# A unified attention-and-convolution kernel: twelve packed fold passes instead of eighteen, and two changes of order between TensorE and ScalarE

**Profile.** The page is one execution under the profiler, slowest core; times in us unless marked ns, Lnnn a source line. Parts: engine busy times, 40 slices in busy tenths (PEclk is TensorE's granted clock), DMA queues, the critical chain, the costliest instruction groups (busy, mean ns, idle before and its releaser), DMA issues.

```text
span 7535.9 us, 194810 instructions
## 1 busy us (share of the span) xinstructions
PE 7230.5 (96%) x55664; PEld 3252.1 (43%) x55664; DVE 4834.3 (64%) x9715; ACT 3866.0 (51%) x7471; POOL 1476.7 (20%) x1750
## 2 busy tenths in 40 slices
PE   2799989999999999999999999999999999899999
PEld 1544434444444444444444444444444433343333
DVE  3477757777777777777777777777777777322222
ACT  0146656666666666666666566666666666400000
POOL 0311112222222222222222222222222101110000
PEclk9789989999999999999999999999999999999999
DMA  3112223232323223232323232323232222321100
GB/s 75 57 58 67 64 57 83 72 83 72 82 74 80 75 75 82 69 83 71 83 68 83 72 83 73 83 71 83 73 82 73 74 56 67 60 47 19 33 18 5
DMA packets 531131, 506.13 MB, mean 67 GB/s; under 512 B 294804, under 2 KB 412255, under 8 KB 529786
## 3 DMA queue, kind: packets, MB, share of 16 engines
q1 hardware_dynamic: 530154, 493.82, 25.3%
HBM read 352.98 MB, written 138.28 MB: 65 GB/s over the span
## 4 chain that ended last, share of the span: by engine, by line
PE 93%; DVE 2%; issue 2%; ACT 1%; DMA 1%; SPq 1%; POOL 0%; ACTq 0%; DVEq 0%; POOLq 0%
PE wsum L888 20%; PE score L877 20%; PE two L869 19%; PE score L1044 9%; PE aux L800 6%; PE aux L838 5%; PE aux L821 4%; PE aux L768 2%; PE two L1030 1%; PE two L1053 1%; PE aux L778 1%; ACT Pt L1123 1%; PE aux L810 1%; PE wsum L1037 1%; DVE mxs L1343 1%
## 5 line engine op out<-in xcount | busy, mean ns | idle before, releaser
L1343 DVE TENSOR_REDUCE mxs<-two 128x1 f32<-128x512 f32 x6144 | 4037.9, 686 | 1638.7 <-PE two L869 1519.3
L1123 ACT ACTIVATE Pt<-score 128x512 f32<-128x512 f32 x6144 | 3456.1, 597 | 2161.1 <-PE score L877 2138.6
L877 PE MATMUL score<-Q,K 111*128 111x512 bf16 x6144 | 2354.2, 384 | 53.2 <-ACT Pt L1123 18.0
L869 PE MATMUL two<-K,Q 108*128 108x512 bf16 x6144 | 2359.5, 384 | 29.3 <-DVE mxs L1343 12.2
L888 PE MATMUL wsum<-Pt,Vh 128*32 128x256 f32 x24576 | 1650.0, 386 | 0.1
L869 PEld LDWEIGHTS two<-K,Q 108*128 108x128 bf16 x6144 | 619.2, 101 | 1151.6 <-DVE mxs L1343 612.6
L877 PEld LDWEIGHTS score<-Q,K 111*128 111x128 bf16 x6144 | 597.4, 97 | 1137.4 <-ACT Pt L1123 947.0
L888 PEld LDWEIGHTS wsum<-Pt,Vh 128*32 128x32 f32 x24576 | 642.2, 109 | 768.1 <-issue 362.6
L1530 POOL COPY Vh<-Vall 128x144 f32 (+1 forms) x384 | 118.0, 307 | 3145.0 <-PE wsum L888 3144.1
L1044 PE MATMUL score<-Vall,w2s 96*128 (+1 forms) x1536 | 674.0, 595 | 0.0
L1477 DVE TENSOR_TENSOR Pt<-score,D 128x512 f32<-128x512 f32 x256 | 177.1, 692 | 675.3 <-PE score L1044 642.8
(11 more groups left out here) (143 smaller groups left out, 3782.1 us busy)
## 6 DMA issues: line engine op xcount, KB each, us to landing
qkp<-parts SPq DMA_DIRECT2D x192, 384.0 KB, 3.4
wc<-wc_all SPq DMA_DIRECT2D x87, 486.0 KB, 4.0
Q<-qkp SPq DMA_DIRECT2D x384, 108.0 KB
K<-qkp SPq DMA_DIRECT2D x384, 108.0 KB
OPc<-o_pad SPq DMA_DIRECT2D x48, 742.5 KB
Rb<-rden_pad SPq DMA_DIRECT2D x192, 185.6 KB
o_pad<-On SPq DMA_DIRECT2D x1536, 20.6 KB
Q<-qkp SPq DMA_DIRECT2D x384, 72.0 KB
```

What stands on the lines that cost most here:

```text
L869: mm(p1_bank(k, par, alone), Q6[0:PROD, par, tile], K6[0:PROD, par, s * SPAN + i * BANK:s * SPAN + (i + 1) * BANK], start=True, stop=True) ...
L877: mm(score[i][:, :], K6[:, par, tile], Q6[:, par, s * SPAN + i * BANK:s * SPAN + (i + 1) * BANK], start=True, stop=True).then_inc(p2_ready, 1)
L1123: act.activation(Pt[:, kt % 4, i * BANK:(i + 1) * BANK], score[i][:, :], ACT.Exp, scale=SCALE).then_inc(exp_done, 1)
L1343: dve.tensor_reduce(mxs[:, s // 2, i, (s % 2) * 8 + q:(s % 2) * 8 + q + 1], p1_bank(2 * (8 * s + q) + i, par, alone), AX_X, ALU.max).then_ ...
```

**Starting point.**

- median of 3 runs: 7539.19 us (7529.84 to 7540.78)
- the profiled execution: 7538.59 us, span 7535.9 us, granted TensorE clock 0.986
- TensorE matmul busy: 96%
- VectorE, ScalarE, GpSimd busy: 64%, 51%, 20%
- chain that ended last: PE 93%; the fold (L838) 5%
- DMA: all queues: 506.13 MB, 67 GB/s

**Task.**

```python
t = x                                             # (4, 32, 64, 64), after a group norm
for wr, br, wqkv, we, be in three_layers:
    cols = unfold(t)                              # 3x3 patches: (4, 288, 4096)
    cols = emha(layernorm(cols), wr, br, wqkv, we, be) + cols
    t = fold(cols)                                # 9 shifted images of 32 channels, added
x = x + x + elu(conv3x3(t)) ...                   # then a second block of per-pixel kernels

def emha(x, ...):                                 # E = 144, 8 heads of 18, 4 spans of 1024 tokens
    xr = wr @ x + br
    q, k, v = wqkv @ xr
    attn = softmax(q.k * SCALE)                   # 1024 x 1024 per head and span
    o = attn @ v
    return we @ o + be                            # 144 -> 288 = 9 taps x 32 channels
```

**Patch.** It does three things. (1) The fold: 40 rows of the second half of the heads are put under the 80 rows of the first half, with the bias row last (121 rows), which gives 9 passes; the other 40 rows stand three times one under another, each shifted by one pixel, so that one pass serves three horizontal taps (120 rows, 3 passes). Instead of 10 loads of a piece there are 22, and instead of 3 loads of its weights 12. GpSimd multiplies 120 partitions instead of 80, with 64 instead of 66 columns in the second plane. (2) For the second half of the odd tiles, the matmul for the exponentials goes in front of the one for the maxima. (3) ScalarE writes the high part of the last 128 keys between its two exponentials of tile 21, not behind tile 20.

```diff
@@ -53,7 +53,12 @@
-FOLDS = (0, 5, 10, 14, 18)
+ODD = NR // 2
+WIDE_K, TALL_K = NR + ODD + 1, 3 * ODD
+PLANE = (2 * ROWS + 2) * PAD
+FOLDS = (0, 3, 6, 9, 12)
 VRING = CHUNKS + LEAD
...
@@ -533,12 +538,26 @@
                 rows = bass.ds(row, 2 * ROWS + 2)
-                sp.dma_start(OPc[0:NR, :, :, :], o_pad[(p // PAIRS) % 2, 0:NR, :, rows, :]).then_inc(post_in, 16)
-                sp.dma_start(OPc[NR:FR, :, :, :], o_pad[(p // PAIRS) % 2, NR:FR, :, rows, :]).then_inc(post_in, 16)
-                for h in range(HEADS // 2):
-                    sp.dma_start(Rb[HR * h:HR * h + HR, :, :, :],
-                                 rden_pad[(p // PAIRS) % 2, h:h + 1, :, rows, :]
-                                 .to_broadcast([HR, 2, 2 * ROWS + 2, PAD])).then_inc(post_in, 16)
+                flat = row * PAD
+                o_img, r_img = o_pad[(p // PAIRS) % 2], rden_pad[(p // PAIRS) % 2]
+                sp.dma_start(OPc[0:NR, 0, :, :], o_img[0:NR, 0, rows, :]).then_inc(post_in, 16)
+                sp.dma_start(OPc[NR:NR + ODD, 0, :, :], o_img[0:ODD, 1, rows, :]).then_inc(post_in, 16)
+                sp.dma_start(OPc[NR + ODD:WIDE_K, 0, :, :], o_img[NR:FR, 0, rows, :]).then_inc(post_in, 16)
+                for h in range(6):
+                    sp.dma_start(Rb[HR * h:HR * h + HR, 0, :, :],
+                                 r_img[h % 4:h % 4 + 1, h // 4, rows, :]
+                                 .to_broadcast([HR, 2 * ROWS + 2, PAD])).then_inc(post_in, 16)
+                for jj in range(TAPS):
+                    shift = TAPS - 1 - jj
+                    n = PLANE - shift
+                    sp.dma_start(OPc[ODD * jj:ODD * jj + ODD, 1, :, :].rearrange("p y x -> p (y x)")[:, 0:n],
+                                 o_img[ODD:NR, 1, :, :].rearrange("p y x -> p (y x)")[:, bass.ds(flat + shift, n)]
+                                 ).then_inc(post_in, 16)
+                    for h in range(2):
+                        to = ODD * jj + HR * h
+                        sp.dma_start(Rb[to:to + HR, 1, :, :].rearrange("p y x -> p (y x)")[:, 0:n],
+                                     r_img[h + 2:h + 3, 1, :, :].rearrange("p y x -> p (y x)")
+                                     [:, bass.ds(flat + shift, n)].to_broadcast([HR, n])).then_inc(post_in, 16)
                 for j in range(4):
...
@@ -547,9 +566,14 @@
                 L = p // (PAIRS * B)
-                sp.dma_start(wes[0:NR, :], we[L, 0:NR, :]).then_inc(we_in, 16)
-                sp.dma_start(wes[NR:FR, 0:9 * C], be_all[L]).then_inc(we_in, 16)
-                sp.dma_start(wes[NR:FR, 9 * C:18 * C], we[L, NR:FR, 9 * C:18 * C]).then_inc(we_in, 16)
+                sp.dma_start(wes[0:NR, 0:9 * C], we[L, 0:NR, 0:9 * C]).then_inc(we_in, 16)
+                sp.dma_start(wes[NR:NR + ODD, 0:9 * C], we[L, 0:ODD, 9 * C:18 * C]).then_inc(we_in, 16)
+                sp.dma_start(wes[NR + ODD:WIDE_K, 0:9 * C], be_all[L]).then_inc(we_in, 16)
+                for jj in range(TAPS):
+                    for i in range(TAPS):
+                        tap = 9 + TAPS * i + jj
+                        sp.dma_start(wes[ODD * jj:ODD * jj + ODD, (9 + i) * C:(10 + i) * C],
+                                     we[L, ODD:NR, tap * C:tap * C + C]).then_inc(we_in, 16)
...
@@ -827,16 +851,17 @@
                 if part == 0:
-                    pe.wait_ge(we_in, START + 48 * loads)
+                    pe.wait_ge(we_in, START + 192 * loads)
                     pe.wait_ge(norm_done, START + p + 1)
                     pe.wait_ge(vt_used, START + turned)
                     pe.wait_ge(new_ready, START + p)
-                for tap in range(FOLDS[part], FOLDS[part + 1]):
-                    a, i, jj = tap // 9, tap % 9 // 3, tap % 3
+                for k in range(FOLDS[part], FOLDS[part + 1]):
+                    i, x = (k // 3, 2 - k % 3) if k < 9 else (k - 9, 0)
+                    a, rows = (0, WIDE_K) if k < 9 else (1, TALL_K)
                     for j in range(4):
                         y = 4 * j + 2 - i
-                        last = mm(aux[0][32 * j:32 * j + 32, 0:4 * IMG], wes[:, tap * 32:(tap + 1) * 32],
-                                  OPc[:, a, y:y + 4, 2 - jj:2 - jj + IMG], start=(tap == 0), stop=(tap == 17))
+                        last = mm(aux[0][32 * j:32 * j + 32, 0:4 * IMG], wes[0:rows, k * C:k * C + C],
+                                  OPc[0:rows, a, y:y + 4, x:x + IMG], start=(k == 0), stop=(k == 11))
                 if part == 3:
...
@@ -951,9 +976,13 @@
                         for half in range(2):
-                            if nxt:
+                            behind = half == 1 and i % 2 == 1
+                            if nxt and not behind:
                                 p1(n + 1, 1 - par, s, i, half, second=first)
                             p2(n, par, s, i, half)
+                            if nxt and behind:
+                                p1(n + 1, 1 - par, s, i, half, second=first)
                             if half == 0 and i % 2 and i >= 3:
...
@@ -1177,6 +1206,8 @@
                             take_o(n - (0 if s else 1), (s - 1) % SPLIT)
+                        if pre and q == 21:
+                            high_part(g, 2)
                         exps(n, s, i, 1)
...
@@ -1190,8 +1221,8 @@
                                 take_rstd(g, aux[1][:, :])
-                            if q in (14, 18, 20):
-                                high_part(g, (14, 18, 20).index(q))
+                            if q in (14, 18):
+                                high_part(g, (14, 18).index(q))
                             if q == 19:
...
@@ -1541,12 +1572,13 @@
-                pool.wait_ge(post_in, START + 160 * (p + 1))
+                pool.wait_ge(post_in, START + 352 * (p + 1))
                 pool.nop(nofuse=True)
                 for a in range(2):
                     for y in range(0, 2 * ROWS + 2, 6):
-                        last = pool.tensor_tensor(OPc[0:NR, a, y:y + 6, :], OPc[0:NR, a, y:y + 6, :],
-                                                  Rb[:, a, y:y + 6, :], ALU.mult)
+                        at = slice(0, PAD if a == 0 else IMG)
+                        last = pool.tensor_tensor(OPc[0:NR + ODD, a, y:y + 6, at], OPc[0:NR + ODD, a, y:y + 6, at],
+                                                  Rb[:, a, y:y + 6, at], ALU.mult)
                 last.then_inc(norm_done, 1)
             pool.wait_ge(setup_dve, SETUP)
...
```

More of the change, by code:

```diff
@@ L160, in preact_block @@
         bes = sb("bes", [32, 9 * C])
-        wes = sb("wes", [FR, 2 * 9 * 32])
+        wes = sb("wes", [WIDE_K, 2 * 9 * 32])
         imgA = sb("imgA", [P, 2 * BANK])
@@ L199, in preact_block @@
         On = sb("On", [P, 2, QB // IMG, PAD])
-        OPc = sb("OPc", [FR, 2, 2 * ROWS + 2, PAD])
-        Rb = sb("Rb", [NR, 2, 2 * ROWS + 2, PAD])
+        OPc = sb("OPc", [WIDE_K, 2, 2 * ROWS + 2, PAD])
+        Rb = sb("Rb", [NR + ODD, 2, 2 * ROWS + 2, PAD])
         tq = sb("tq", [P, 4, PAD])
@@ L396, in _ @@
                              .rearrange("p (a m) -> p a m", a=2), wqkv[L]).then_inc(wload, 16)
-                sp.dma_start(wes[:, :], we[L]).then_inc(wload, 16)
+                sp.dma_start(wes[0:FR, :], we[L]).then_inc(wload, 16)
                 sp.dma_start(col[0:EK, 0:2], br[L]).then_inc(wload, 16)
@@ L606, in step @@
                     if post and par == 0 and s == 1:
-                        sp.wait_ge(post_in, START + 160 * (p + 1))
+                        sp.wait_ge(post_in, START + 352 * (p + 1))
                         sp.nop(nofuse=True)
@@ L751, in _ @@
                     last = mm(misc[0:32, P:P + 9 * C], bv[:, a:a + 1].to_broadcast([FR, 32]),
-                              wes[:, a * 9 * C:(a + 1) * 9 * C], start=(a == 0), stop=(a == 1))
+                              wes[0:FR, a * 9 * C:(a + 1) * 9 * C], start=(a == 0), stop=(a == 1))
                 last.then_inc(wprep_pe, 1)
```

**Forecast.** TensorE was taken to bound the kernel in the 96 steps, with VectorE and ScalarE waiting for it. Terms -140, -150, -15 and +80 sum to about -225 us: 7310 us forecast, between 7190 and 7470.

**Effect.** Slower: a run takes 2.3% more time than it did.

The kernel after took 7706.02 us (median of 4 runs, 7696.59 to 7716.21) against 7536.85 us before (median of 4): ratio 1.0226, 95% interval 1.0207 to 1.0245. It is slower by 169 us; 7310 us was forecast.

The account below looks back on a forecast made before the run.

Parts of the forecast that it names:

- The added issuing of SyncE, put at +80 us: 21 more issues take SyncE 7 to 9 us; TensorE stalls 1 to 3 us in most of 43 piece-loading steps: +80 us.
- The prediction's way to the other side: Each added SyncE issue costs 0.63 us, copies land behind larger loads: 9 us stall in 43 steps, +390 us, 7620 us; slower 0.12.
- The fold, put at -140 us, all on the path: Each of 48 pieces loses six passes, 24 TensorE matmuls, 2.9 us, all on the path: -140 us.
- That more rows would not lengthen one: In the fold, a matmul of 121 rows was taken to cost what one of 81 rows does.
- The order of the two scores, put at -150 us: Exponentials' score first saves about 0.2 of 3.11 us in eight of sixteen tile pairs: 1.6 us a step, 96 steps, -150 us.
- The copy inside tile 21, put at -15 us: ScalarE's copy of the high part, moved inside tile 21, was perhaps worth -15 us.

**Why the prediction was wrong.**

*The added issuing of SyncE, put at +80 us.* This is the step that failed, and it is the main cause of the measured outcome: the 21 more DMA issues stand in SyncE's program ahead of small transfers that TensorE and ScalarE soon need, and putting these transfers first gained 277 us. Two things were wrong. First, only one reader of that queue was looked at. The copies of the maxima, needed at tile 16 of the 32 tiles of a step, cost TensorE 2.2 us in each step that loads a piece, within the 1 to 3 us foreseen. The larger stall was not in the sum at all: the store of the sums stands a few entries further back, ScalarE cannot reuse its buffer before that store has landed, and in the step read from the trace it waited 4.57 us at tile 18, TensorE 3.70 us behind it; tiles 19 to 21 grew by 5.19 us. Second, the delay of the copies was put at 7 to 9 us; they were issued 9.5 us later in the mean, 10.25 in the step read. With the gain of the orders inside it, the step that loads a piece became 7.71 us longer. The prediction's way to the other side had the issuing in it and 7620 us, but by another account: 0.63 us for each added issue and copies that land behind the larger loads, with a stall of 9 us. An added issue cost 0.45 us (9.5 us for 21), the copies landed 1.2 us after their issue, and the store of the sums was not in that account either.

*That it is the issuing was shown by two runs.* 21 loads of 5 KB added to the kernel before, in that place, made it 326 us slower. With the new kernel's loads left as they are, but issued behind the copies of the maxima and the store of the sums, it took 7429.4 us instead of 7706.0, and was then 1.4% faster than before. The Trainium skill, "DMA: Bandwidth & Descriptors", section "Issuing engines are not separate DMA queues", says that the time the sequencer takes to initiate a DMA is usually small relative to the DMA itself. One issue is small here too, 0.47 us on SyncE, where the store of the sums landed 3.1 us after its last issue; it was the sum of the issues in program order, not the moving of bytes, that cost.

*Not all of the loss is these two waits.* Where the step that loads a piece ends and the next begins (tile 31), TensorE paused for 0.94 us in the mean in the kernel after and for 1.97 us with the packed fold alone; with the 21 loads added to the old fold it did not. So this comes with the packed fold's program and not with the issuing. In the trace's records of the DMA queue of kind "instruction" (queue 8, 16 KB each), one transfer ends 2.07 to 2.59 us before the first matmul for the exponentials of every even step from 12 to 84, in all three kernels with the packed fold; in the three with the old one the last ends 3.57 to 5.98 us before it. That points to the loading of TensorE's program, whose loop the change made shorter. No run separates it, so this cause is argued and not shown.

*The fold, put at -140 us, all on the path.* The matmuls cost what they should: 40 records of the old fold took 2.42 us, and 24 of the new one 1.49 to 1.54 us where nothing paused. That more rows would not lengthen one was right, 385 ns against 384. The Trainium skill, "TensorE: Matmul & The Clock Gate", section "Step-by-step: what each phase is for", tells of a matmul as a stream in which one column enters in each cycle, and names no cost of the rows; of the rows the trace agrees, since groups of four of the fold's matmuls start 0.22 us apart with 81 rows and with 121. But the four tiles that fold gave back only 2.37 us a piece instead of 2.9 in the kernel after, and 2.1 us is the difference between the kernel with the small transfers first and the one with the orders alone. The first of them, tile 1, is the one that gives less (0.52 us of 0.97; 0.63 without step 10, where TensorE waited 29.8 us instead of 24.9 for GpSimd's first product): in some steps TensorE paused inside the fold, waiting for nothing that the profile shows. With the fold's loads out of the way the whole fold was worth 40 us (7469.7 to 7429.4). Timeline of the kernel with the small transfers first, one tile 1 with its pause:

```profile
2206.61 0.61 PE L864 MATMUL aux<-OPc,wes 121*32 121x256 f32 x5
2207.78 1.49 PE L864 MATMUL aux<-OPc,wes 121*32 121x256 f32 x19 [0.56 <-issue]
```

The seven pauses of this kind in that kernel end 1.3 to 1.5 us after a transfer of kind "instruction" has ended. What causes this pause, and what is left of 1.04 us in the odd steps (0.46 at tile 21, 0.41 at tile 31), stays open; no run separates them.

*The order of the two scores, put at -150 us, eight pairs of tiles a step at 0.2 us.* The mechanism was right, its size less than half: with the two orders alone the kernel gained 68 us. In a plain pair after, the wait for the exponential that had been 0.20 us is gone: matmuls start 0.22 us apart up to the third one of those for the exponentials. But the matmul for the maxima, now 0.22 us later, began to wait for VectorE (0.30 us, 0.08 of it waiting), and the last one for the exponentials starts 0.33 us after it, 0.11 of it waiting for ScalarE. Timeline, TensorE and its weight loads:

```profile
3061.95 0.38 PE L894 MATMUL two<-K,Q 108*128 108x512 bf16 x1
3062.17 0.38 PE L902 MATMUL score<-Q,K 111*128 111x512 bf16 x1
3062.46 0.10 PEld L894 LDWEIGHTS two<-K,Q 108*128 108x128 bf16 x1 [0.22 <-DVE mxs L1374]
3062.47 0.39 PE L894 MATMUL two<-K,Q 108*128 108x512 bf16 x1
3062.80 0.10 PEld L902 LDWEIGHTS score<-Q,K 111*128 111x128 bf16 x1 [0.24 <-ACT Pt L1152]
3062.80 0.39 PE L902 MATMUL score<-Q,K 111*128 111x512 bf16 x1
```

The pair is 3.05 us against 3.11: 0.06 us gained, not 0.2. A gain of 0.2 us came at three tiles with a projection behind them (14, 18 and 24), and none at three others that have one too (10, 16 and 22); why these three is open. The next bounds, VectorE's maxima and ScalarE's exponentials, stood a tenth of a microsecond behind the wait that was taken away, and the sum took the whole shift as won.

*The copy inside tile 21, put at -15 us.* In every kernel that has the two orders, tile 21 is 0.24 us longer in even steps and tile 20, which the copy left, 0.16 us shorter; no run has this copy alone, so its share is open, but a gain is not seen.

**What to carry to other kernels.**

Before adding DMAs to an engine that issues for everyone, list what stands behind them in its program and when each of those is needed, and not only the nearest one: here the nearest cost 2.2 us and the next one 5.2. Twelve passes instead of eighteen bought 2.4 us of TensorE with 10 us of another engine's program; the same loads, placed behind two small groups of transfers, cost 1 us in each step that loads a piece. When one wait is shortened, the gain ends at the next bound, so read how far the other two engines are behind it.

**What the runs showed of the hardware.**

A stall of TensorE can cost more than its own length. In the kernel after, TensorE had stood 3.70 us from 3035.94 on; the granted clock from 3038.7 to 3045.5 was 0.50, the lower of the two levels (1.2 instead of 2.4 GHz), and consecutive matmuls of 512 columns were 0.43 us apart there instead of 0.22. Busy us of TensorE, its weight loads, VectorE, ScalarE and GpSimd in three stretches; the granted clock is the number after them:

```profile
3020.00:3038.70 18.70, 13.84 (x121) 6.09 (x119) 11.64 (x23) 8.23 (x15) 8.28 (x9) 1.00 0.26 66
3038.70:3045.50 6.80, 5.86 (x29) 1.99 (x33) 2.92 (x7) 4.19 (x9) 1.24 (x2) 0.50 0.23 74
3045.50:3060.00 14.50, 14.47 (x120) 7.42 (x112) 9.94 (x17) 10.10 (x22) 5.37 (x8) 1.00 0.14 46
```

The mean granted clock of the whole execution fell from 0.986 to 0.969, and rose to 0.983 when the stall was taken away with the fold left in. In steps 12 to 85 the trace's clock records have the lower level for 225 us in the kernel after, for none in the kernel before, and for 10 us with the small transfers first. Behind the stall the 16 matmuls that sum exponentials with values took 1.94 us instead of 1.07, and tile 20 took 1.51 us in the mean, against 1.07 in the even steps. Tiles 19 to 21 grew by 5.19 us, of which TensorE's wait is 3.37 (128.1 us in 38 steps). The other 1.8 us is, as an estimate from these numbers, for the most part the lower clock; no run separates it.

The size of a load hardly mattered to its issue: 0.47 us for 5 KB in 40 rows, and 3.07 us for six loads of 95 KB each, 0.51 us a load.
